# A four-layer graph network: two attention walks' factor one tick later, kept rows brought back in pieces, a normalisation moved into the stage behind it

### Which function is being tuned?

```python
h = relu(layernorm(x)); x = x + L0(h)   # softmax over heads of one edge per node
h = relu(layernorm(x)); x = x + L1(h)   # degree-normalised graph convolution
h = relu(layernorm(x)); x = x + L2(h)   # edge attention, output projection, feed-forward
h = relu(layernorm(x)); x = x + L3(h)   # GAT attention, bias, layernorm

# layer 2 (layer 3 alike, with leaky_relu logits from per-node and per-edge terms)
scores = einsum('ehd,ehd->eh', q[dst], k[src] + ep[:, None, :]) * scale * ew[:, None]
m    = segment_max(scores, dst)
ex   = exp(scores - m[dst])
s    = segment_sum(ex, dst)
out  = segment_sum((ex / s[dst])[:, :, None] * v[src], dst) @ Wo + bo
x    = x + alpha * out
x    = x + beta * (gelu(layernorm(x) @ W1 + b1) @ W2 + b2)
```

### Which lines change?

In both walks the exponential `drop` goes from tick 14 to 15, `diag` from tick 15 to tick 0 of the next group, the factor's matmul from tick 0 to 1, and in tick 1 `fac` from the first to the second of the three places that VectorE's body has for these operations (`now(tick, place, groups back)`). The eight stores of the run flags leave the block that computes them and stand behind the index loads of layer 0's block. The kept rows come back in five pieces with a semaphore each, ahead of the weights on the same queue, with no wait in that block; denominators stand ahead of the first use. Layer 2's ReLU normalisation is done tile by tile inside `attention_output`, and the fold of the second gain stands behind that stage.

```diff
+                for h in range(H):
+                    sp.dma_start(k.runs.ap().rearrange("(r s h) n -> r s h n", s=CF, h=H)[:, :, h, :],
+                                 k.flags[:, :, :]).then_inc(k.s_runs, 16)
...
-                sp.wait_ge(s_v, 10)
-                for h in range(H):
-                    sp.dma_start(k.runs.ap().rearrange("(r s h) n -> r s h n", s=S, h=H)[:, :, h, :],
-                                 flags[:, :, :]).then_inc(k.s_runs, 16)
...
-            "whole", "rise", "diag", "subtract", "fac"]
+            "whole", "rise", "subtract", "diag", "fac"]
...
-                    if g := now(15, 1):
+                    if g := now(0, 1, 2):
                         b, par, pair = g
                         dve.wait_ge(s_drop, b + 1)
                         nc.vector.scalar_tensor_tensor(out=diag[:, :], in0=k.ident[0:H, 0:H], scalar=drop[:, 0:1],
...
-                    if g := now(1, 0, 2):
+                    if g := now(1, 1, 2):
                         b, par, pair = g
                         dve.wait_ge(s_pe, move(b, "factor"))
                         nc.vector.tensor_scalar(fac[:, par, :], px[:, 192:192 + H], 1.0, None, ALU.add).then_inc(s_stat, 1)
...
-                    if g := group(it, u, 0, 2):
-                        pe.wait_ge(s_stat, stat(g[0], "subtract"))
+                    if g := group(it, u, 1, 2):
+                        pe.wait_ge(s_stat, stat(g[0], "diag"))
                         wait(pe, s_stat, stat(g[0] - 1, "fac"))
                         nc.tensor.matmul(px[:, 192:192 + H], sel0[:, :], diag[:, :], start=True, stop=True).then_inc(s_pe, 1)
...
-                    if g := group(it, u, 14, 1):
+                    if g := group(it, u, 15, 1):
                         b, par, pair = g
                         act.wait_ge(s_stat, stat(b, "rise"))
                         wait(act, s_stat, stat(b - 1, "diag"))
...
+def bring_back(nc, k, xr, s_rows, pairs, s_pairs):
+
+    with nc.Block() as block:
+        @block.sync
+        def _(sp):
+            for n, s in enumerate(s_rows):
+                cs = slice(n * BACK * D, min(NT, (n + 1) * BACK) * D)
+                sp.dma_start(xr[:, cs], k.x_dram.ap()[:, cs]).then_inc(s, 16)
+            for (tile, source), s in zip(pairs, s_pairs):
+                sp.dma_start(tile, source).then_inc(s, 16)
...
-def attention_output(nc, k, y, wo, bo, alpha, rd):
+def attention_output(nc, k, xr, y, wo, bo, alpha, rd, s_rows, s_w):
...
+                    pool.wait_ge(s_norm, t + 1)
...
+                dve.wait_ge(s_w, 48)
...
+                    if t % BACK == 0:
+                        act.wait_ge(s_rows[t // BACK], 16)
+                    nc.scalar.activation(y[:, t * D:(t + 1) * D], xr[:, t * D:(t + 1) * D], ACT.Relu,
+                                         bias=k.nb_x[:, t:t + 1], scale=k.rs_x[:, t:t + 1]).then_inc(s_norm, 1)
                     act.wait_ge(s_t, t + 1)
                     wait(act, s_o, t - 1)
                     nc.scalar.activation(at[:, u % 2, :], pt[u % 2][:, 0:D], ACT.Copy).then_inc(s_at, 1)
-                ticks(act, NT, U, 0, body)
+                for t in range(NT):
+                    body(t // U, t % U)
...
+                pe.wait_ge(s_w, 48)
...
-def layer3_rows(nc, k, xr, y, rd, bias):
+def layer3_rows(nc, k, xr, y, rd, bias, s_rows, s_w):
...
+                    if t % BACK == 0:
+                        act.wait_ge(s_rows[t // BACK], 16)
                     nc.scalar.activation(y[:, ds(t * D, D)], xr[:, ds(t * D, D)], ACT.Relu, bias=k.nb[:, ds(t, 1)],
                                          scale=k.rs[:, ds(t, 1)]).then_inc(s_n, 1)
-                ticks(act, NT, U, 0, body)
+                for t in range(NT):
+                    body(t // U, t % U)
...
+                pool.wait_ge(s_w, 48)
...
-            load(nc, "ld3", [(xrv, k.x_dram.ap()), (wot[:, :, :], rows_of(wo)), (bot[:, :], spread(bo)), (wf1t[:, :, :], rows_of(wf1)),
-                             (bf1t[:, :], column(bf1)), (wf2t[:, :, :], rows_of(wf2, FT)), (bf2t[:, :], spread(bf2)),
-                             (gain[:, :], column(ln2_g)), (shift[:, :], column(ln2_b)), (al_[:, :], spread(alpha)),
-                             (be_[:, :], spread(beta))])
+            s_rows = [s.enter_context(nc.semaphore(f"rows2_{n}")) for n in range(-(-NT // BACK))]
+            s_out, s_ff = s.enter_context(nc.semaphore("w_out")), s.enter_context(nc.semaphore("w_ff"))
+            bring_back(nc, k, xrv, s_rows,
+                       [(wot[:, :, :], rows_of(wo)), (bot[:, :], spread(bo)), (al_[:, :], spread(alpha)),
+                        (wf1t[:, :, :], rows_of(wf1)), (bf1t[:, :], column(bf1)), (wf2t[:, :, :], rows_of(wf2, FT)),
+                        (bf2t[:, :], spread(bf2)), (gain[:, :], column(ln2_g)), (shift[:, :], column(ln2_b)),
+                        (be_[:, :], spread(beta))], [s_out] * 3 + [s_ff] * 7)
+            denominators(nc, "p12", k, rd[:, :])
+            attention_output(nc, k, xrv, y[:, :], wot, bot[:, :], al_[:, 0:1], rd[:, :], s_rows, s_out)
+            with nc.Block() as block:
+                @block.sync
+                def _(sp):
+                    sp.wait_ge(s_ff, 16 * 7)
             fold_gain(nc, k, "fgf", wf1t, FF, gain, shift, bf1t[:, :], True)
-            denominators(nc, "p12", k, rd[:, :])
-            normalized(nc, "p14", k, xrv, y[:, :], ACT.Relu, k.rs_x, k.nb_x, False)
-            attention_output(nc, k, y[:, :], wot, bot[:, :], al_[:, 0:1], rd[:, :])
             row_stats(nc, "p15", k, None)
             feed_forward(nc, k, y[:, :], xrv, wf1t, bf1t, wf2t, bf2t[:, :], be_[:, 0:1])
...
-            load(nc, "ld5", [(xrv, k.x_dram.ap()), (b3[:, :], spread(bias3)), (g3[:, :], spread(gamma3)), (be3[:, :], spread(beta3))])
+            s_rows = [s.enter_context(nc.semaphore(f"rows3_{n}")) for n in range(-(-NT // BACK))]
+            s_out = s.enter_context(nc.semaphore("w_rows"))
+            bring_back(nc, k, xrv, s_rows, [(b3[:, :], spread(bias3)), (g3[:, :], spread(gamma3)),
+                                            (be3[:, :], spread(beta3))], [s_out] * 3)
             denominators(nc, "p20", k, rd[:, :])
-            layer3_rows(nc, k, xrv, y[:, :], rd[:, :], b3[:, :])
+            layer3_rows(nc, k, xrv, y[:, :], rd[:, :], b3[:, :], s_rows, s_out)
             row_stats(nc, "p23", k, None)
```

More of the change, by code:

```diff
@@ L48 @@
 EPS = 1e-5
+BACK = 12
 BIG = 1e30
@@ L931, in run_flags @@
     with ExitStack() as c:
-        flags = keep.enter_context(nc.sbuf_tensor("rf_f", [R, S, RW], F32))
+        k.flags = flags = keep.enter_context(nc.sbuf_tensor("rf_f", [R, S, RW], F32))
         keys = [c.enter_context(nc.sbuf_tensor(f"rf_k{n}", [R, S, P], F32)) for n in range(3)]
@@ L1505, in attention_output @@
         po = [c.enter_context(nc.psum_tensor(f"ao_o{n}", [P, 512], F32)) for n in range(2)]
-        s_row, s_bias = sem("ao_srow"), sem("ao_sbias")
+        s_row, s_bias, s_norm = sem("ao_srow"), sem("ao_sbias"), sem("ao_snorm")
         s_a, s_t, s_at, s_o, s_y = sem("ao_sa"), sem("ao_st"), sem("ao_sat"), sem("ao_so"), sem("ao_sy")
```

### What does the profiler show before the change?

One profiled execution on the slowest core, in us unless ns is written; L12 is line 12 of the kernel. 1 busy time (PEld: TensorE's weight loads), 2 busy tenths in 40 slices (PEclk: granted clock), 3 DMA queues, 4 the chain that ended last, 5 costly groups with the idle time before them and its releaser, 6 DMA issues. The chain is left out here.

```text
span 5271.2 us, 90053 instructions
## 1 busy us (share of the span) xinstructions
PE 3425.7 (65%) x15000; PEld 2519.5 (48%) x15001; DVE 3203.6 (61%) x6949; ACT 2383.5 (45%) x6815; POOL 2877.1 (55%) x2869
## 2 busy tenths in 40 slices
PE   1042666666664677777777777489984777777760
PEld 0031455555553555555555455269973444444430
DVE  6534455555555568888888888372224666666649
ACT  2132555555552325555555555533342555555553
POOL 2134577777773036666666666150006777777736
PEclk9976888989896888888898988699996777777775
DMA  4321566666673256666667766300024444444431
GB/s 131 91 74 52 154 191 194 187 195 195 189 196 110 107 175 203 205 206 206 205 203 207 210 202 199 116 1 0 0 90 129 135 136 136 133 136 135 134 105 49
DMA packets 548134, 754.21 MB, mean 143 GB/s; under 512 B 203411, under 2 KB 421873, under 8 KB 547533
## 3 DMA queue, kind: packets, MB, share of 16 engines
q0 software_dynamic: 154832, 464.50, 31.4%
q1 hardware_dynamic: 393212, 288.80, 17.7%
HBM read 625.45 MB, written 129.11 MB: 143 GB/s over the span
## 5 line engine op out<-in xcount | busy, mean ns | idle before, releaser
L1301 PE MATMUL e_sum<-xr 128*128 128x264 f32 x3328 | 1298.3, 511 | 362.5 <-ACT e_sum L1352 199.0
L1083 POOL DMA_INDIRECT e_got<-t_kv,srct x832 | 898.6, 1080 | 521.4 <-DVE xr L1245 321.1
L1301 PEld LDWEIGHTS e_sum<-xr 128*128 128x128 f32 x3328 | 695.0, 237 | 581.9 <-issue 485.5
L1083 POOL DMA_INDIRECT e_got<-t_xp,srct x832 | 826.3, 993 | 259.0 <-issue 248.1
L1394 ACT ACTIVATE acc<-e_sum x1664 | 646.2, 388 | 709.0 <-PE e_sum L1301 628.4
L678 POOL DMA_INDIRECT l_got<-t,srct x832 | 826.5, 993 | 253.6 <-issue 186.0
L763 PE MATMUL l_sum<-l_got,l_sel 128*128 128x256 f32 x1664 | 582.0, 457 | 364.0 <-DMA l_got<-t,srct 334.3
L1322 PE MATMUL e_pq<-acc,xr 128*128 x1664 | 538.6, 456 | 83.3 <-DVE xr L1271 56.8
L811 ACT ACTIVATE acc<-l_sum x832 | 318.7, 383 | 535.4 <-PE l_sum L763 416.9
L763 PEld LDWEIGHTS l_sum<-l_got,l_sel 128*128 128x128 f32 x1664 | 307.4, 218 | 445.1 <-issue 429.0
L1245 DVE TENSOR_TENSOR xr<-e_got,e_ex 128x1056 f32<-128x1056 f32 x416 | 517.4, 1244 | 0.0
(11 more groups left out here) (303 smaller groups left out, 5737.4 us busy)
## 6 DMA issues: line engine op xcount, KB each, us to landing
e_selt<-one_hot_rows SPq DMA_DIRECT2D x416, 128.0 KB, 4.0
l_ef<-in_edge_attr_dram SPq DMA_DIRECT2D x832, 32.0 KB
one_hot_rows<-l_turned SPq DMA_DIRECT2D x208, 128.0 KB
one_hot_columns<-l_selb SPq DMA_DIRECT2D x208, 128.0 KB
e_selb<-one_hot_columns SPq DMA_DIRECT2D x208, 128.0 KB, 3.8
l_got<-t,srct POOLq DMA_INDIRECT x832
layer_edge_part<-l_ep SPq DMA_DIRECT2D x52, 256.0 KB
xr<-layer_edge_part SPq DMA_DIRECT2D x52, 256.0 KB, 2.8
```

Source lines behind the costliest of these rows:

```text
L1083: pool.indirect_dma_start(got[:, t % U, :], None, table, bass.IndirectOffsetOnAxis(k.src[:, t:t + 1], 0)).then_inc(s_got[t % U // 4], 16)
L1301: nc.tensor.matmul(banks[:, ds(own_bank[0][a % IN_PE], AW)], sel[:, a % RING, :], wgt[:, a % RING, :], start=False, stop=True, skip_group_ ...
```

### How long did it take before?

| what | value |
|---|---|
| median of three runs | 5262.77 us |
| the profiled execution | 5273.07 us, span 5271.2 us |
| PE, DVE, ACT, POOL busy | 3425.7, 3203.6, 2383.5, 2877.1 us |
| mean TensorE clock granted | 0.831 |
| DMA from 200 to 260 us | 4.27 MB on the hardware queue; eight `runs<-rf_f` stores of 425.8 KB |
| DMA from 3360 to 3380, 3380 to 3400 us | 334 and 118 GB/s |
| DMA from 350 to 450 us (layer 0's gathers) | 45 and 46 GB/s |
| means: output stage's eviction L1550; walk 2's multiply L1271; its query matmul L1322 | 383; 677; 456 ns |
| 3460 to 3480 us (layer 2's output stage) | PE 17.39, DVE 17.60, ACT 5.44 us busy of 20 |

### What happened to the run time?

The edit cost 1.6% of the run time.

The changed kernel takes 5347.18 us, the median of four runs (5342.28 to 5357.36), against 5262.48 us before beside it: ratio 1.0165, 95% interval 1.0147 to 1.0183. It is 85 us slower.

A forecast was written before the change was run, and what follows sets the result against it. It took GpSimd's gather issue to set walk 3, gathers to be VectorE's main wait in walk 2, and loads to hold the stages around them. Sum: 5262.8 - 20 - 37 - 5 + 8 = 5209 us, range 5174 to 5242.

The forecast's parts named there:

- The early load: Before VectorE's first fold: moving the flag stores cuts its 28.3 us stand to an estimated 8 us load, 20 us less.
- Layer 2's output stage: Behind walk 2: 69 us before the stage becomes 24 for loads, 5 for the fold, 3 for GpSimd's adds; 37 us less.
- Layer 3's rows: Behind walk 3: the load stays exposed, denominators and first normalisations hide, 5 us less of VectorE's 32.5 us wait.
- Walk 3: GpSimd waited only 3.7 of 400 us for VectorE, so VectorE's 66.4 us for the factor are slack: zero change.
- Walk 2: Factor's matmul behind two query matmuls: about 1 us more idle per group, mostly absorbed by the gathers' wait; 8 us lost.
- The strongest way to a slower end: In walk 2 the factor behind the queries costs 1.6 us per group, unhidden, 83 us: 5284 us; slower given 0.04.

### Why was the prediction wrong?

The forecast was 5209 us, 54 less than before; measured were 5347.18, 85 more. Three of its terms held, walk 3's came out at its value in part by luck, and walk 2's was wrong by its size and so turned the sign. With the operations of both walks back at their old ticks and the rest kept, the kernel took 5207.54 us against 5266.98 of its kernel before: 59.4 us won, where these terms together were forecast at 62.

The main cause of the measured outcome is that TensorE's program has the factor's matmul, one tick later, behind the tick's sum and the two query sums, and VectorE waits for it in every one of walk 2's 52 groups: 193.5 us in all, where it was 18.4. Walk 2 took 1597.5 us, where it was 1457.8. With nothing changed but this one matmul issued first in its tick, the kernel took 5192.09 us instead of 5347.18, walk 2 of it 1455.8, and the wait was 1.7 us.

The early load: 20 us were forecast for taking 3.4 MB of flag stores from in front of a weight load. VectorE's wait for that barrier fell from 28.3 to 5.8 us, 22.5 us less; up to walk 2 the profiled run was 26.7 us shorter, and 17.0 to 29.1 us in the profiles of four variants that kept this part. VectorE's wait for layer 0's gathers, beside which the stores now run, was 73.3 us where it had been 73.5. It held.

Layer 2's output stage: 37 us were forecast and the stretch from walk 2 to walk 3 is 37.8 us shorter. The sum held better than its parts, and that was luck: two errors cancelled. The stage was taken to start 24 us after the walk and started after 30.5: SyncE was issuing transfers until 26.4 us after it, and the denominators came behind that. GpSimd's adds were to cost VectorE 3 us, but the stage (VectorE's first scaling to its last statistics) took 70.0 us where it was 74.5. The fold behind it took 4.3 us of TensorE instead of 7.0; it follows a stage at a granted clock of 1.00 and had 0.86 itself, where it had 0.50 before. In four variants with the same fold it took 4.5 to 6.6 us.

Layer 3's rows: 5 us were forecast for hidden denominators; the part behind the walk is 5.3 us shorter, and GpSimd's first bias starts 19.9 us after the walk's last eviction instead of 24.9.

Walk 3: VectorE's wait for the factor was called slack, as GpSimd issued gathers almost without a wait. VectorE's wait grew from 172.0 to 180.9 us and the walk took 1132.6 us against 1133.2, so the zero held. Its reason held only in part: GpSimd's wait for VectorE grew from 11.0 to 29.9 us, and the length stayed because the gathers themselves took 810.9 us instead of 826.3; why they did, no run shows. With the factor's matmul first in its tick GpSimd's wait was 0.3 us and the walk 1112.5 us. In all six profiles the walk is GpSimd's gathers, the time between two issues and this wait, added up, plus 45.6 to 47.9 us.

Walk 2: this step failed. The forecast said that the factor's matmul comes behind two query sums and adds about 1 us of idle time to each group, and that most of it comes out of the gathers' wait right behind it, so that 8 of 52 us are lost. Two sizes in it were wrong. First, the added wait is 3.4 us per group ((193.5 - 18.4) / 52), not 1. The queries alone were counted, at about 1.0 us. Left out was the step's own sum, which in that tick stands 1.77 to 2.74 us for a cleared bank in 50 of 52 groups, because ScalarE's clears are behind an exponential that waits for VectorE. (In its old tick the factor stood behind a sum too; in one group of the kernel before that one waited 0.58 us, and VectorE then 0.26.) And the two query sums, four matmuls, took 1.03 us in 19 groups but 1.34 to 2.07 us in 31. In one of the long ones they took 1.91 us, and the granted clock from the sum to the factor was 0.54, against 0.84 as the walk's mean. Two stretches of the changed kernel show it, the whole walk and 3.4 of the 3.69 us in which VectorE stood in that group; columns are the stretch, its length, busy us (and count) of TensorE's matmuls, its weight loads, VectorE, ScalarE and GpSimd, then granted clock, DMA share and GB/s:

```profile
1876.00:3474.00 1598.00, 1144.76 (x3744) 783.18 (x3744) 1199.04 (x2081) 788.36 (x2190) 897.53 (x833) 0.84 0.63 184
2614.70:2618.10 3.40, 3.34 (x9) 2.28 (x9) 0.04 (x1) 2.84 (x8) 1.74 (x2) 0.54 0.90 265
```

0.54 is near the lower of the clock's two levels (1.2 of 2.4 GHz). TensorE had stood 1.77 us just before; it had also done so two groups later, where the clock stayed at 1.00 and the same four took 1.03 us. With the factor put ahead of the queries and behind the sum, walk 2 took 1518.0 us instead of 1597.5; ahead of both, 1455.8. So the queries are worth 79.5 us and the sum with its bank's wait 62.2. That the bank's wait, and not the sum's own 1 us, is most of the second number is read from the traces; no run had the clears elsewhere. Nor did any run hold the clock. An estimate of its share: had the four query matmuls taken 1.03 us in each of the 50 groups instead of 1.56 on average, they would have been 26 us shorter, a third of the queries' part. Over the walk the mean granted clock fell from 0.88 to 0.84.

Second, the gathers' wait could not absorb it. It fell by 57.7 us (148.4 to 90.7), a third of the 175.1 us that the factor added, and two small waits of VectorE gave back another 22.0. But the wait for the heads' matmul, nine ticks further on, grew by 43.5 us (35.8 to 79.3); why, no run isolates. 44 of 52 us were to be hidden, 85%; in all, 36.2 of 175.1 us were, 21%.

On the order of TensorE's matmuls, the trace has them in the order of the program: the diagonal was ready at 2613.77 us, and the factor's matmul started at 2617.43 us, after the sum and the queries, although it needed nothing of theirs. The Trainium skill, page "TensorE: Matmul & The Clock Gate", section "Step-by-step: what each phase is for", says that the engine only pulls weight loads forward and that "The MATMULs themselves stay in program order". The trace agrees with that rule, and an operation's tick alone does not say when its result is there.

The strongest way to a slower end had been named, with this very mechanism and 1.6 us a group, none of it hidden, and given one chance in twenty-five. It was the right mechanism with too small a size: net it was 139.7 / 52 = 2.7 us a group. The queries alone, which it had in mind, were worth 79.5 / 52 = 1.5; the sum and its bank were the rest.

### What carries over to other kernels?

When an operation is moved by one tick of a software pipeline, look at what stands ahead of it in the engine that runs it and what those instructions wait for: the price is their waits as well as their durations. A small result that another engine stands for is a candidate for the first place in its tick; this one move was worth 155 us here. An idle time of one engine (ScalarE's 227.2 us before the exponential in walk 2) says nothing of a gain, and a wait nearby is a poor reserve until a run has shown it: of 175.1 us that were added, the gathers' wait took up 57.7.

### What did the runs show of the hardware?

SyncE's issue of transfers was a cost that the forecast did not have. In the block that brings the rows back nothing waits for data, yet the block behind it began only when SyncE had issued all fifteen transfers. Timeline of the changed kernel behind walk 2 (SPq is SyncE's queue):

```profile
3479.38 1.37 SPq L1438 DMA_DIRECT2D wf1t<-in_L_gnn_W_dram  x1
3480.79 6.37 SPq L1438 DMA_DIRECT2D bf1t<-in_L_gnn_b_dram  x1
3487.20 5.97 SPq L1438 DMA_DIRECT2D wf2t<-in_L_gnn_W_dram  x1
3493.21 5.08 SPq L1438 DMA_DIRECT2D bf2t<-in_L_gnn_b_dram  x1
...
3500.24 0.52 DVE L1826 TENSOR_SCALAR rd<-acc 128x392 f32<-128x392 f32 x1 [36.84 <-PEq L1431]
...
3503.90 0.60 ACT L1564 ACTIVATE y<-xr,nb_x,rs_x 128x256 f32<-128x256 f32 x1 [30.12 <-PEq L1821]
```

Most issues take 0.3 to 0.5 us, but three, two of them of bias vectors, with the row pieces and then the feed-forward weights under way, took 6.37, 5.97 and 5.08 us. The denominators, which need no transfer, started at 3500.24 us, 26.8 us after the walk's last eviction, while the row pieces had landed 6.1 to 12.6 us after their issue. So the pieces hid nothing of themselves here. In the kernel before, two of eleven issues behind walk 2 took 15.70 and 4.67 us, and all of them 25.4 us, against 24.4 us for the fifteen after: the pieces left the length of this block much as it was. In layer 3, with eight transfers, the issue was over in 4 us and the denominators started 5.4 us after the walk. Why SyncE was held there, by descriptors outstanding or in some other way, no run tells.
